# Expert tiles of 256 rows taken in pairs as halves of a 512-row tile, their b2 eviction on VectorE

**Profile.** One profiled execution on the slowest core, in us unless ns is written; L12 is line 12 of the kernel. 1 busy time (PEld: TensorE's weight loads), 2 busy tenths in 40 slices (PEclk: granted clock), 3 DMA queues, 4 the chain that ended last, 5 costly groups with the idle time before them and its releaser, 6 DMA issues. The chain is left out here.

```text
span 1226.6 us, 30754 instructions
## 1 busy us (share of the span) xinstructions
PE 1056.8 (86%) x7411; PEld 800.6 (65%) x7411; DVE 925.2 (75%) x2651; ACT 961.8 (78%) x3475; POOL 926.3 (76%) x1294
## 2 busy tenths in 40 slices
PE   3699999999999999999999999999941999999910
PEld 2268777777777777777777777777830555558810
DVE  2887788887888888788888878887543677777845
ACT  3788888888888887888888788888621999989943
POOL 2786778888888888888888888888763366667644
PEclk8699999999999999999999999999965999999965
DMA  8300000000000000000000000000004332212156
GB/s 266 108 26 4 6 3 15 17 15 12 12 13 12 13 16 14 11 12 13 12 13 16 14 11 12 13 12 17 17 25 122 114 102 94 76 66 73 59 209 210
DMA packets 50418, 57.47 MB, mean 47 GB/s; under 512 B 7772, under 2 KB 38351, under 8 KB 50292
## 3 DMA queue, kind: packets, MB, share of 16 engines
q1 hardware_dynamic: 32628, 34.57, 9.4%
q0 software_dynamic: 8640, 16.87, 3.9%
q10 hardware_dynamic: 9024, 4.72, 1.3%
HBM read 33.08 MB, written 23.97 MB: 47 GB/s over the span
## 5 line engine op out<-in xcount | busy, mean ns | idle before, releaser
L468 POOL TENSOR_TENSOR roped<-roped,rope_b 128x512 f32<-128x512 f32 x256 | 334.2, 1306 | 85.3 <-DVE rope_b L922 80.5
L653 ACT ACTIVATE squares<-unit 128x128 f32<-128x128 f32 x1024 | 271.5, 291 | 18.7 <-PE unit L1065 17.9
L653 ACT ACTIVATION_READ_ACCUMULATOR squares<-unit 128x1 f32 x1024 | 225.1, 222 | 0.0
L908 DVE TENSOR_TENSOR roped<-unit,cos_sb 128x512 f32<-128x512 f32 x256 | 173.5, 678 | 61.4 <-ACT squares L653 60.6
L1323 POOL DMA_INDIRECT y_rows<-y_out,place_y x142 | 147.5, 1039 | 93.6 <-DVE y_out L1424 56.1
L620 ACT ACTIVATE probs<-scores,rr 128x256 f32<-128x256 f32 x256 | 123.8, 483 | 100.5 <-PE scores L1101 73.7
L922 DVE TENSOR_TENSOR rope_b<-unit,sin_sb 128x512 f32<-128x512 f32 x256 | 173.5, 678 | 0.0
L498 POOL DMA_INDIRECT x_rows<-rows,place x128 | 126.1, 985 | 33.7 <-issue 32.6
L1140 PEld LDWEIGHTS unit<-ident,roped 128*128 128x128 f32 x1024 | 119.1, 142 | 42.6 <-POOL roped L468 16.3
L1140 PE MATMUL unit<-ident,roped 128*128 128x128 f32 x1024 | 136.6, 277 | 8.6 <-ACT k_t L672 3.9
L876 DVE SCALAR_TENSOR_TENSOR acc<-pv,den,acc 128x128 f32<-128x128 f32 x448 | 135.6, 338 | 0.3
(11 more groups left out here) (212 smaller groups left out, 2978.1 us busy)
## 6 DMA issues: line engine op xcount, KB each, us to landing
back<-y_rows SPq DMA_DIRECT2D x16, 512.0 KB, 5.3
tile_x<-x_rows SPq DMA_DIRECT2D x25, 258.0 KB, 2.8
x_all<-in_L_attn_x SPq DMA_DIRECT2D x32, 128.0 KB, 2.2
out_x<-sums ACTq DMA_DIRECT2D x16, 256.0 KB, 4.2
tile_x<-x_rows SPq DMA_DIRECT2D x21, 129.0 KB, 2.1
y_rows<-y_out,place_y POOLq DMA_INDIRECT x142
k_t<-in_L_ffn_W SPq DMA_DIRECT2D x2, 1024.0 KB, 10.4
ga_b<-mod_dram SPq DMA_DIRECT2D x32, 64.0 KB, 2.8
```

Source lines behind the costliest of these rows:

```text
L468: pool.tensor_tensor(out=roped[parity][:, u, heads], in0=roped[parity][:, u, heads], in1=rope_b[:, u % 2, heads], op=ALU.add).then_inc(S[" ...
L653: nc.scalar.activation(squares[:, c * D:(c + 1) * D], UN[0][:, c * D:(c + 1) * D], ACT.Square, accum_out=ssq[parity][:, u * H + c:u * H + ...
L908: nc.vector.tensor_tensor(out=roped[parity][:, u, heads].rearrange("p (g c) -> p g c", c=D // 2), in0=UN[0][:, heads].rearrange("p (g c) - ...
```

**Old kernel.**

| what | us |
|---|---|
| median of the timed runs | 1231.46 |
| the profiled execution: its time / its span | 1228.61 / 1226.6 |
| busy in the span: TensorE / VectorE / ScalarE / GpSimd | 1056.8 / 925.2 / 961.8 / 926.3 |
| 1070 to 1100 (512-row tiles), busy: TensorE / VectorE / ScalarE / GpSimd | 30.00 / 22.45 / 27.45 / 20.55 |
| 1130 to 1160 (256-row tiles), busy: TensorE / VectorE / ScalarE / GpSimd | 29.98 / 23.95 / 29.71 / 20.05 |

**Computes.**

```python
h = _layernorm(x) * (1 + cb) + sb                      # 8192 tokens x 128
scores = softmax(h @ Wr + br); _, top_idx = top_k(scores, 2)
hid = gelu(einsum('btc,ecd->bted', h, W1) + b1)        # 8 experts, 128 -> 512
expert_out = einsum('bted,edc->btec', hid, W2) + b2    # 512 -> 128
x = x + gb * einsum('bte,btec->btc', weights, expert_out)
```

**Modification.** The 256-row tiles become 22 instead of 21 and go in 11 pairs. A pair is one step of 512 rows whose halves have their own table entry: two loads, two GELUs for each chunk, and `up` and `down` matmuls of 256 columns with each half's weights. Everything else of a pair is done on 512 columns at once. There are 36 steps instead of 46. For pairs, `y_cols` is written by VectorE, in two halves, ahead of its wait for `y_turned`. The 512-row tiles keep their instructions.

```diff
-    NSMALL = NTILES - 2 * NBIG
-    NT = NBIG + NSMALL
+    NPAIR = -(-((K * NTOK + E * (TILE - 1)) // TILE - 2 * NBIG) // 2)
+    NSMALL = 2 * NPAIR
+    SPARE = 2 * NBIG + NSMALL - K * NTOK // TILE
+    NENT = NBIG + NSMALL
+    NT = NBIG + NPAIR
...
+        def parts(i):
+            return [(i, 0, BIG)] if i < NBIG else [(NBIG + HALVES * (i - NBIG) + k, k * TILE, TILE)
+                                                   for k in range(HALVES)]
...
         @block.scalar
-                if BACK:
+                if BACK and n - 2 < NBIG:
...
-                        nc.scalar.activation(hidden[parity][:, k, 0:some],
...
+                        for one, cols in mine:
+                            nc.scalar.activation(hidden[parity][:, k, cols],
+                                                 UP[k // 2][:, (k % 2) * 512 + cols.start:(k % 2) * 512 + cols.stop],
+                                                 ACT.Gelu, bias=b_t[:, bass.ds(one * FC + k, 1)], scale=1.0 / WS)\
+                                .then_inc(S["gelu_done"], 1)
...
         @block.vector
+                if BACK and n - 2 >= NBIG:
+                    i = n - 2
+                    wait(dve, "down_done", i + 1)
+                    wait(dve, "back_done", i - 1)
+                    for one, cols in experts_of(i):
+                        nc.vector.tensor_scalar(y_cols[parity][:, cols], DN[parity][:, cols], 1.0 / WS,
+                                                b_t[:, bass.ds(one + E * FC, 1)], ALU.mult, ALU.add)\
+                            .then_inc(S["y_cols_done"], 1)
...
         @block.tensor
+                        for one, at in mine:
+                            dst = UP[k // 2][:, (k % 2) * 512 + at.start:(k % 2) * 512 + at.stop]
+                            cols = bass.ds(one + k * P, P)
+                            nc.tensor.matmul(dst, w1_hi[:, cols], x_hi[parity][:, at], start=True, stop=False)
+                            nc.tensor.matmul(dst, w1_hi[:, cols], x_lo[parity][:, at], start=False, stop=False)
+                            ins = nc.tensor.matmul(dst, w1_lo[:, cols], x_hi[parity][:, at], start=False, stop=True)
+                        ins.then_inc(S["up_done"], 1)
...
-                    for k in range(FC):
...
+                    for one, at in columns_of(i):
+                        dst = DN[other][:, at]
+                        for k in range(FC):
```

More of the change, by code:

```diff
@@ L37, in adaln_block @@
     TILE = 2 * P
-    NTILES = (K * NTOK + E * (TILE - 1)) // TILE
-    SPARE = NTILES - K * NTOK // TILE
     BIG = 2 * TILE
     NBIG = -(-(K * NTOK - E * (BIG - 1)) // BIG)
-    NSMALL = NTILES - 2 * NBIG
-    NT = NBIG + NSMALL
+    NPAIR = -(-((K * NTOK + E * (TILE - 1)) // TILE - 2 * NBIG) // 2)
[3 more added lines that the diff above has]
+    NT = NBIG + NPAIR
     REGION = NTOK + TILE
@@ L68, in adaln_block @@
         token_at = sb("token_at", [P, NTT, K])
-        table = sb("table", [P, 3, NT], I32)
+        table = sb("table", [P, 3, NENT], I32)
         counts_i = sb("counts_i", [P, E], I32)
@@ L197, in adaln_block @@
         ones_e = sb("ones_e", [P, E])
-        entry_no = sb("entry_no", [P, NT])
-        entry_row = sb("entry_row", [P, NT])
+        entry_no = sb("entry_no", [P, NENT])
+        entry_row = sb("entry_row", [P, NENT])
         big_i = sb("big_i", [P, E], I32)
@@ L211, in adaln_block @@
         tiles_to = sb("tiles_to", [P, E])
-        behind = squares[:, 0:NT * E].rearrange("p (i e) -> p i e", e=E)
-        tile_e = sb("tile_e", [P, NT])
-        tile_r = sb("tile_r", [P, NT])
+        behind = squares[:, 0:NENT * E].rearrange("p (i e) -> p i e", e=E)
+        tile_e = sb("tile_e", [P, NENT])
+        tile_r = sb("tile_r", [P, NENT])
         filler = sb("filler", [P, TILE // P, RW])
@@ L396, in _ @@
             pool.memset(ones_e[:, :], 1.0).then_inc(S["iota_done"], 1)
-            for size, entries in ((BIG, slice(0, NBIG)), (TILE, slice(NBIG, NT))):
+            for size, entries in ((BIG, slice(0, NBIG)), (TILE, slice(NBIG, NENT))):
                 some = entries.stop - entries.start
@@ L1000, in _ @@
                                          in1=by_entry(big_to[:, 1:E + 1], NBIG), op=ALU.is_ge))
-            link(nc.vector.tensor_tensor(out=behind[:, NBIG:NT, :], in0=by_expert(entry_no[:, NBIG:NT], NSMALL),
+            link(nc.vector.tensor_tensor(out=behind[:, NBIG:NENT, :], in0=by_expert(entry_no[:, NBIG:NENT], NSMALL),
                                          in1=by_entry(small_to[:, 1:E + 1], NSMALL), op=ALU.is_ge))
@@ L1017, in _ @@
                                          in1=by_entry(big_step[:, :], NBIG), op=ALU.mult))
-            link(nc.vector.tensor_tensor(out=behind[:, NBIG:NT, :], in0=behind[:, NBIG:NT, :],
+            link(nc.vector.tensor_tensor(out=behind[:, NBIG:NENT, :], in0=behind[:, NBIG:NENT, :],
                                          in1=by_entry(small_step[:, :], NSMALL), op=ALU.mult))
@@ L1022, in _ @@
                                          op=ALU.add))
-            link(nc.vector.scalar_tensor_tensor(out=table[:, 1, NBIG:NT], in0=tile_r[:, NBIG:NT],
-                                                scalar=small_row[:, 0:1], in1=entry_row[:, NBIG:NT],
+            link(nc.vector.scalar_tensor_tensor(out=table[:, 1, NBIG:NENT], in0=tile_r[:, NBIG:NENT],
+                                                scalar=small_row[:, 0:1], in1=entry_row[:, NBIG:NENT],
                                                 op0=ALU.add, op1=ALU.add))
@@ L1250, in adaln_block, with parts_to, loaded @@
         YR = ps("y_turned", [P, 512])
-        def size(i):
-            return BIG if i < NBIG else TILE
+        HALVES = BIG // TILE
+        def parts(i):
+            return [(i, 0, BIG)] if i < NBIG else [(NBIG + HALVES * (i - NBIG) + k, k * TILE, TILE)
+                                                   for k in range(HALVES)]
+        def parts_to(i):
+            return sum(len(parts(j)) for j in range(i))
+        def loaded(i):
+            return 16 * sum(len(parts(j)) for j in range(i % SLOTS, i + 1, SLOTS))
         def stored(i):
-            return 16 * sum(size(j) // P for j in range(i % SLOTS, i + 1, SLOTS))
+            return 16 * (BIG // P) * (i // SLOTS + 1)
         first = [UP[0][:, k * 512:k * 512 + GT * M].rearrange("p (g m) -> p g m", g=GT) for k in range(2)]
@@ L1270, in entries, with values @@
         def entries(e, column):
[L1273 to L1277, removed]
+            registers = [[e.alloc_register(f"entry{k}_{m}") for m in range(HALVES)] for k in range(SLOTS)]
+            def values(i):
+                most = (E - 1, E * REGION + SPARE * TILE, (E - 1) * F)[column]
+                return [(e.snap(registers[i % SLOTS][k], min_val=0, max_val=most - (some if column == 1 else 0)),
+                         slice(at, at + some)) for k, (_, at, some) in enumerate(parts(i))]
             def fetch(i):
                 if 0 <= i < NT:
-                    e.reg_load(registers[i % SLOTS], table[0:1, column, i:i + 1])
-            return value, fetch
+                    for k, (entry, _, _) in enumerate(parts(i)):
+                        e.reg_load(registers[i % SLOTS][k], table[0:1, column, entry:entry + 1])
+            return values, fetch
         block = experts.enter_context(nc.Block())
@@ L1287, in _ @@
         def _(sp):
-            first_row, fetch = entries(sp, 1)
+            first_rows, fetch = entries(sp, 1)
             fetch(0)
@@ L1295, in body @@
                     i = n + SLOTS - 1
-                    at, some = i % SLOTS, size(i)
+                    at = i % SLOTS
                     wait(sp, "places_ready", i - SLOTS + 1)
-                    sp.dma_start(tile_x[at][:, 0:some // P, :], x_rows[bass.ds(first_row(i), some), :]
-                                 .rearrange("(p s) c -> p s c", p=P)).then_inc(S[f"tile_in{at}"], 16)
+                    for row, cols in first_rows(i):
+                        some = cols.stop - cols.start
+                        sp.dma_start(tile_x[at][:, cols.start // P:cols.stop // P, :],
+                                     x_rows[bass.ds(row, some), :].rearrange("(p s) c -> p s c", p=P))\
+                            .then_inc(S[f"tile_in{at}"], 16)
                     fetch(i + 1)
@@ L1321, in body @@
                     wait(pool, "y_step", 2 * (i + 1))
-                    for s in range(size(i) // P):
+                    for s in range(BIG // P):
                         pool.indirect_dma_start(
@@ L1335, in _ @@
         def _(act):
-            expert, fetch = entries(act, 0)
+            experts_of, fetch = entries(act, 0)
             fetch(0)
@@ L1345, in body @@
                     wait(act, "t_done", i + 1)
-                    nc.scalar.activation(x_hi[other][:, 0:size(i)], XT[0][:, 0:size(i)], ACT.Copy)\
+                    nc.scalar.activation(x_hi[other][:, :], XT[0][:, :], ACT.Copy)\
                         .then_inc(S["x_hi_done"], 1)
-                if BACK:
```

(75 more changed lines are left out.)

**After the run.** Run time stayed within half a per cent, up by 0.50%.

The changed kernel took 1235.51 us (median of 12 runs, 1234.52 to 1238.80), the kernel before 1230.19 us (12 runs, 1227.01 to 1234.31): 1.0050 times as long, 95% interval 1.0037 to 1.0063, or 5.3 us more.

A forecast was written before the change was run, and what follows sets the result against it. It took TensorE to allow about 6.05 us a pair, with VectorE's y_cols ahead of y_turned making it 6.3. Drain 10 us more, steps 4 less, one us of overlap back: 5 us slower, 1236.5 us, range 1230 to 1242.

The forecast's parts named there:

- The steps gain 4 us: 256-row part, first small step to start of the last: ten pair steps take 63 us instead of 67, 4 us gained.
- those 6.3: Length of a pair's step: put at 6.3 us, against 6.56 for two small steps and 6.05 allowed by TensorE alone.
- VectorE's y_cols hold up y_turned: Pair step on VectorE: y_cols (0.84 us) must precede y_turned, so 1.6 us instead of 1.36; the idle time hides only part.
- The drain loses 10 us: From the last step's start to the last store: all links double with 512 rows, 10 us more.
- 20.3 against 10: Drain lengths: last store 20.3 us after the last step's start with the change, issued 10 us after it before.
- the last eight stores: Drain: y_out of the last pair but one at 9.9 us, then eight stores at 1.31 us each, giving 20.3.
- The sum: Whole kernel: drain 10 us more minus steps' gain of 4 makes 6 us slower, cut to 5 for unseen overlap.
- some overlap that I don't see: Whole kernel: unspecified overlap may give one us back, turning 6 us slower into 5.
- The way to the other side: Pairs at 6.05 us, drain 6 us more instead of 10, size-change stall avoided: about 1229 us, faster; no separate chance given.

**Why the prediction was right.**

The prediction gave 5 us more and named the balance: the steps of the 256-row tiles gain some 4 us, the drain behind them (from the start of the last step to the last store) loses 10. Measured in time: 5.3 us more (1235.51 against 1230.19 us, 1.0050 with 1.0037 to 1.0063). The balance and the drain were right in kind; the reason given for the length of a pair's step was not, and part of the agreement is luck.

- **Main cause.** The time went into the indirect stores that GpSimd issues at the end, four for a pair. A store takes 0.98 us and 0.30 us of issue, 1.29 us from one to the next, and in the changed kernel nothing but issue is in front of any of them from 1137 us to the last one's end at 1181.8. When 18 of the 256-row halves are through, both kernels are level (y_out ends 78.00 and 78.27 us after the x_hi of the last 512-row tile), but then twelve stores are left instead of eight (4.45 us more), and the first of them starts 2.29 us behind its y_out instead of 0.78 (1.5 us more). The last store ends 6.2 us later. With the last pair taken as two single steps the results came 1.65 us sooner and the stores' end 0.1 us (95.80 against 95.89 us): the queue of stores decides. Without the 22nd half, and its two stores, the end came at 92.85 us, 3.0 us sooner. With six stores left out ahead of the last three pairs, 7.7 us of GpSimd's work, it came 1.55 us sooner, which is what the queue had been late; the last twelve stores still ran without a pause.
- **The steps gain 4 us.** Nearly right in size: the part from the first `up` to that of the last step took 61.7 us instead of 66.8, 5.1 us gained, since a pair took 6.17 us in the mean where the prediction had 6.3. Its reason for those 6.3 failed: it had VectorE's y_cols hold up y_turned, which would make the stretch ahead of y_pos 0.24 us longer than in a 512-row step. That stretch, from x_lo to y_pos, took 2.28 us instead of 2.38; the step is longer than 6.05 us because the rest of it is, with `hid_lo` in it (3.83 us instead of 3.67 in one step, 4.2 in the longest), partly by waits for ScalarE's `hid_hi`. With y_cols of the pairs back on ScalarE the steps were 6.16 us and the kernel took 1235.75 us, which can't be told from the change; only in the trace the stores' end came 1.5 us sooner. In the small steps of before VectorE had no idle time ahead of y_pos, and there the hold-up is real: with the 21 single tiles of before and only their y_cols on VectorE, a step took 3.41 us instead of 3.28 and the kernel 1.0041 times as long (1.0027 to 1.0055).
- **The drain loses 10 us.** Right: from the first `up` of the last step to the end of the last store it is 22.3 us instead of 11.4, 10.9 more. The prediction had 20.3 against 10, both too low. For the kernel before it took the second last store for the last (1.3 us). For the changed one it began the last eight stores right behind y_out of the last pair but one; they began 2.1 us behind it, 1.3 more than a free queue needs, since the queue was late. That the queue would be late wasn't seen: the prediction priced its rate only for the last eight stores, not for the whole stage. That these errors, 1.4 and 2.0 us, nearly cancel in the difference is luck.
- **The sum.** 0.4 (the first pair's `up` comes that much later) - 5.1 + 10.9 = 6.2 us in the traces, where the prediction's terms gave 6. The microsecond that it then took off for "some overlap that I don't see" had no cause of its own, so its nearness to the timed 5.3 us is luck too: executions differ by as much elsewhere (1.3 us ahead of the changed part, 1.0 behind it).
- **The way to the other side (pairs at 6.05 us, stores more spread out).** The pairs came near it with 6.17 us; the stores did not spread. Sooner results only waited in the queue.

**What to carry to other kernels.**

An engine that is busy two thirds of the time can still set the end: at the end of a stage, count what it has left to issue when the last results arrive, at its own rate, and compare that in both kernels at the same amount of finished work. Take the rate from the changed kernel where you can: here the stores of one window took 1.25 us each in the mean instead of 1.02. Larger steps deliver results in larger lots, so more of that queue stands behind the last results, and bringing the very last results 1.65 us sooner gained 0.1 us here. A padding tile costs its full share of such a queue: the two stores of the 22nd half, whose rows are all skipped, took 0.98 us each like the others.

**What the runs showed of the hardware.**

- **A store that starts inside a hid_lo takes longer.** hid_lo is a VectorE operation with two inputs and its output in SBUF. In the changed kernel's trace four stores took 1.87 to 2.01 us instead of 0.98. Two of them with the store behind the second, and the VectorE rows at the second:

```profile
1139.77 2.01 POOL L1342 DMA_INDIRECT y_rows<-y_out,place_y  x1 [0.30 <-issue]
...
1146.02 1.87 POOL L1342 DMA_INDIRECT y_rows<-y_out,place_y  x1 [0.31 <-DVE y_out L1456]
1148.19 1.44 POOL L1342 DMA_INDIRECT y_rows<-y_out,place_y  x1 [0.30 <-issue]
```

```profile
1145.21 0.69 DVE L1456 SCALAR_TENSOR_TENSOR y_out<-y_turned,y_pos 128x512 f32<-128x512 f32 x1
1145.82 1.22 DVE L1464 TENSOR_TENSOR hid_lo<-hidden,hid_hi 128x1024 f16<-128x1024 f32 x1
```

  The store at 1146.02 started 0.20 us into the hid_lo and ended at 1147.89, that is 0.85 us behind its end (1147.04). One that started later in a hid_lo ended as far behind it: the store at 1134.33, 0.85 us into the hid_lo of 1133.48 to 1134.70, ended at 1135.55. Every store longer than 1.05 us in that part overlaps a hid_lo. What the stores took above 0.98 us adds up to 6.2 us over the last 44 stores, and to 2.6 over the 42 of before. The Trainium skill, "SBUF — State Buffer", section "SBUF: two separate sides", says that VectorE and GpSimd share a port pair under an exclusive lock, which a VectorE operation with two SBUF inputs takes too, against a GpSimd operation that reads SBUF; these rows agree with a hold. In its part "A bandwidth-pool intuition that's wrong" the page has a DMA blocked until some 115 ns behind the end of a VectorE `tensor_copy`; the store here went on for 0.85 us. No run took the overlap away, so what it costs the kernel wasn't measured by itself.
- **Lateness keeps itself up.** From 1115 to 1134 us the queue of the changed kernel was free: the first store of a pair began 0.8 us behind its y_out, 0.85 us into hid_lo, and took 1.22 us. Then came one pause of 1.65 us ahead of the store at 1137.20, for which the trace names no cause (the kernels with one or two single tiles at the end show the same pause at the same store). From there on the last store of a pair began inside the hid_lo of the next step, for pairs 28 to 31 only 0.1 to 0.2 us into it, and took 1.87 to 2.01 us, and the first store of the next pair could only follow it. In each of the pairs 29 to 33 that first store began 2.29 or 2.30 us behind its y_out (pair 30: 1148.19, y_out ended at 1145.90). At 1.29 us a store the queue would have made up a microsecond in each step; the longer last store took it away again. With six stores left out the first store of every pair behind that place began 0.8 us behind its y_out, and none took longer than 1.22 us.
- **TensorE's clock fell in the drain, without effect on the end of the stores.** In the changed kernel the granted clock went from 1.00 to 0.50 (2.4 to 1.2 GHz) at about 1168.8 us, after TensorE had waited 2.27 us for y_cols, and back at 1172.1. In the same kernel with six stores left out it waited 2.28 us at the same place and the clock stayed at 1.00, so the wait alone does not decide it. Two windows of the changed kernel (us, busy us and instructions by engine, then granted clock, DMA share, GB/s):

```profile
1165.00:1170.00 5.00, 2.73 (x21) 2.05 (x19) 3.72 (x6) 0.53 (x1) 4.08 (x4) 0.89 0.13 52
1170.00:1172.00 2.00, 2.00 (x11) 1.45 (x10) 0.00 (x0) 0.00 (x0) 1.39 (x3) 0.50 0.10 37
```

  The last `down` took 4.45 us in the changed kernel and 2.78 in the one with six stores left out, whose last y_out ended 1.9 us sooner. The stores of pair 35 began directly behind those of pair 34 in both, so the end of the stores shows nothing of it.
